# Two graph layers and routed experts on one core: node blocks laid from the back, block products in eight chunks, four chunks fetched by ScalarE, routing from unnormalised rows

## The chip, the cores and the metric

The kernel runs on one core of a Trainium2 chip. A core has TensorE (PE: matrix products, accumulated in PSUM), VectorE (DVE), ScalarE (ACT), GpSimd (POOL), SyncE (SP, which only issues transfers) and 16 DMA engines. Each engine runs its own instruction list in order; semaphores make one wait for another. The metric is the device time of the whole program in microseconds; lower is better. Times of one kernel differ by some tenths of a per cent from run to run.

## The reference

```python
N, D, R, E = 2500, 256, 8, 40000          # nodes, features, relations, edges (sorted by dst)
x = x + gnn(layernorm(x))                 # two relational layers, ReLU between them:
#   layer(h): agg[d] = sum over edges (s, d, r) of h[s] @ W[r];  agg + h @ self_w + b
x = x + ffn(layernorm(x))                 # 8 experts, top 1:
#   logits = ln(x) @ gate_w + gate_b;  probs = softmax(logits);  idx = argmax
#   pos = running count of idx;  kept = pos < C (391);  buf[idx, pos] = ln(x)
#   y = (relu(buf @ w1 + b1) @ w2 + b2)[idx, pos] * prob * kept
```

Layer normalisation has no scale and no shift, so a logit of a node is also (x @ gate_w - mean * column sums of gate_w) * inv_std + gate_b.

## The kernel before, in words

The 40000 edges are cut into 313 chunks of 128 edges. For each chunk, 128 rows of 256 features are fetched from a table in HBM (the layer's input) by the edges' sources; PE multiplies them with a one-hot matrix that DVE makes (L1138), which sums the rows by (relation, destination in a window of 14 nodes); DVE adds the sums into `accum` in SBUF (L1142). The edges are sorted by destination, so 16 chunks feed one block of 128 nodes. When a block's last chunk is in (`closes`), PE multiplies its sums by the eight relations' weights: 16 products of 128 x 256 (L810), beside two products for the self weights (L798) and one for the bias (L800).

All of it follows a written-out order in chunk numbers: `turn_after`, `self_after`, `w_steps_after` and `finish_after` say behind which chunk PE, ACT and DVE do a block's steps, and each engine's list is made by walking through the chunks. Before, the 16 products of a block are spread over 14 chunks. There are 20 blocks; the last holds 68 nodes, and its products and a part of those of the block ahead of it come after the last chunk.

Of each layer's 313 chunks POOL fetches 308 by one indirect DMA each into a ring of 20 buffers (L483). The five chunks in `SINGLE` are fetched by SP, row by row: it loads 8 indices into registers (L378) and issues 8 transfers of one row (L381), 16 times over. POOL may overwrite a ring buffer only after PE has used it (`claimed` and `summed`), so it can be up to some 16 chunks ahead of PE.

ACT copies turned blocks out of PSUM (L588), in layer 1 applies the ReLU (L593) and sends the block to the second table (L596), and clears `accum` (L606). Layer 2's first gather waits for all 20 blocks of that table. In layer 2 DVE adds the block to x instead (`add_block`, L1155) and takes its statistics.

Routing works in four batches of blocks, (0-6), (6-12), (12-16) and (16-20); the first three run inside layer 2, the last behind it. A batch: DVE turns the statistics into mean and inverse deviation (`norm_step`, a square root on ACT), normalises each block (L1057), PE turns the normalised block (L821), ACT copies it (L620), PE multiplies by the gate (L829), and DVE goes from logits to places (L1177 to L1228) with an exponential on ACT and a running count on PE (L837 to L841). POOL then scatters the batch's blocks to the experts' buffers (L518). SP loads them back (L433), and the eight experts follow.

Of the kernel before, what the change touches and what calls it, by code (L numbers as in the profile page):

```python
# [17 lines left out]
LAST = N - (NK - 1) * P  # L18
# [9 lines left out]
SUMS = 4  # L28
# [11 lines left out]
STEPS_OF = PER_BLOCK - 2  # L40
# [13 lines left out]
WINDOW_PASSES = -(-N // WIN)  # L54
# [3 lines left out]
BATCHES = ((0, 6), (6, 12), (12, 16), (16, 20))  # L58
# [15 lines left out]
def closes(b):  # L74

    return CHUNKS if b == NK - 1 else (NK - 1) * PER_BLOCK + 2 if b == NK - 2 else (b + 1) * PER_BLOCK + LATE


def opens(b):

    return (b - HELD) * PER_BLOCK + 2 * PER_BLOCK + EARLY


def turn_after(b):
    return min(b * PER_BLOCK + 8, CHUNKS - 5)


def self_after(b):
    return min(b * PER_BLOCK + 12, CHUNKS - 2)


def w_steps_after(b, u):

    first, slots = closes(b) + 2, STEPS_OF if b < NK - 2 else 8
    done = lambda v: min(W_STEPS, max(0, -(-(v - first) * W_STEPS // slots)))
# [11 lines left out]
def gated_at(j):  # L107
    return batch_at(j) + 9 + BATCHES[j][1] - BATCHES[j][0]
# [4 lines left out]
assert all(gated_at(j) + 14 < CHUNKS for j in EARLY_BATCHES)  # L113
assert all(finish_after(b) < opens(b + HELD) for b in range(NK - HELD))


def routing_chunk(j, step):

    a, g, rows = batch_at(j), gated_at(j), BATCHES[j][1] - BATCHES[j][0]
    before = (a + 1, a + 1, a + 2, a + 4, a + 4, a + 5)  # L120
    after = (g, g + 1, g + 3, g + 4, g + 5, g + 6, g + 7, g + 8, g + 11, g + 12, g + 13, g + 14)
    return (before + tuple(a + 6 + i for i in range(rows)) + after)[step]


def routing_steps(j):
    return range(18 + BATCHES[j][1] - BATCHES[j][0])


def build(nc, io, out):
    with ExitStack() as ctx:  # L130
# [27 lines left out]
        here = sb("here", [P, NK])  # L158
# [9 lines left out]
        gnn_bias = sb("gnn_bias", [1, 2, D])  # L168
        stats = sb("stats", [P, NK, 6])
# [12 lines left out]
        carry = sb("carry", [P, 2, EXPERTS])  # L182
        turned_rows = sb("turned_rows", [128, 2, H, P])
        turned_normed = sb("turned_normed", [128, 2, H, P])
        pass_sums = sb("pass_sums", [WIN, D])
        single = sb("single", [P, 2, D])
        single_src = sb("single_src", [1, len(SINGLE) * P], I32)
        slot_info = [sb(f"slot_info{v}", [SLOT_TILE, SLOT_TILES, 2], U32) for v in range(2)]
        w_raw = sb("w_raw", [128, FT * D * 2])
        w_hi, w_lo = sb("w_hi", [128, FT * D * 2], R32), sb("w_lo", [128, FT * D * 2], R32)  # L190
# [38 lines left out]
        def first_weights(w):  # L229
            return w[:, 0:2048].rearrange("p (h f) -> p h f", h=H)  # L230

        def second_weights(w):
            return w[:, 2048:4096].rearrange("p (t d) -> p t d", t=FT)
# [4 lines left out]
        def rows_of(b):  # L238
            return P if b < NK - 1 else LAST

# [3 lines left out]
        block_sum = [bank[2 + i][:, 0:D] for i in range(2)]  # L244
# [3 lines left out]
        before_bank = bank[0][:, NK * EXPERTS:NK * EXPERTS + 6 * EXPERTS].rearrange("p (k e) -> p k e", e=EXPERTS)  # L248


        edges_in, gate_in, bias_in, gnn_bias_in = sem("edges_in"), sem("gate_in"), sem("bias_in"), sem("gnn_bias_in")
        single_src_in = sem("single_src_in")
        x_in = [sem(f"x_in{i}") for i in range(4)]
# [5 lines left out]
        bias_turned, bias_copied = sem("bias_turned"), sem("bias_copied")  # L259
        var_ready, std_ready = sem("var_ready"), sem("std_ready")  # L260
# [284 lines left out]
        def _(act):  # L545
# [92 lines left out]
            for l in range(2):  # L638
                S, F = L[l], again[l]
                for u in range(CHUNKS):  # L640
# [11 lines left out]
                    if l == 1 and u == 60:  # L652
                        split_w1(0)
# [751 lines left out]
```

## Time and profile before

| what | value |
|---|---|
| three runs, median | 1052.8 us (1051.23 to 1054.91) |
| the profiled execution | 1051.07 us, span of its instructions 1049.3 us |
| layer 1, first to last gather issued | 31.7 to 417.1 us |
| layer 2, first to last gather issued | 437.8 to 824.4 us |
| last routing and dispatch | 844.7 to 868.1 us |
| experts | 874.9 us to the end |
| PE busy | 893.8 us (85% of the span) |
| POOL busy | 652.2 us (62%) |
| DVE busy | 587.7 us (56%) |
| ACT busy | 219.6 us (21%) |

The busy shares are means over stages with different limits. The chain of work that ended last is put together from PE (47%), POOL (21%), DMA (15%) and waits that the profile cannot attribute (13%); which of them decides is to be read in each stage. POOL's busy time leaves out what it spends between two gathers.

### The profile page before, as it was taken

How to read it: one execution, taken by the hardware profiler on the slowest of the kernel's cores; microseconds unless marked ns; L12 is line 12 of the kernel's file. 1: busy time of each engine (PE TensorE's matmuls, PEld its weight loads, DVE VectorE, ACT ScalarE, POOL GpSimd, SP SyncE). 2: the span in 40 equal slices, each digit the busy share in tenths (PEclk: the TensorE clock that was granted, in tenths of full speed). 3: DMA queues.
4: the chain of work that ended last, by engine and by line, in shares of the span. 5: the costliest groups of instructions: out<-in, count | busy, mean ns of one | idle time of the engine just before them, and what ended most of it. 6: DMA issues, size and time to landing. Idle time of an engine off the chain costs nothing.

```text
span 1049.3 us, 20350 instructions
## 1 busy us (share of the span) xinstructions
PE 893.8 (85%) x5192; PEld 770.5 (73%) x5192; DVE 587.7 (56%) x1733; ACT 219.6 (21%) x321; POOL 652.2 (62%) x695
## 2 busy tenths in 40 slices
PE   1597997998897999788899997989999946999992
PEld 1476786887776877676786786878777745999992
DVE  6744454454543644244475665455656423789994
ACT  4001111111111212101111121012112013566561
POOL 3677777777777777277777777777777720031223
PEclk9989899898998999869899999999999966999996
DMA  8334635435436444133434435434444412645630
GB/s 263 119 108 119 188 113 154 153 112 144 117 113 223 119 115 145 37 107 113 143 109 118 144 113 148 113 113 112 117 114 116 155 40 76 199 138 167 187 93 19
DMA packets 73909, 133.66 MB, mean 127 GB/s; under 512 B 18280, under 2 KB 49034, under 8 KB 73785
## 3 DMA queue, kind: packets, MB, share of 16 engines
q0 software_dynamic: 32784, 85.78, 28.5%
q1 hardware_dynamic: 35022, 40.89, 12.5%
q10 hardware_dynamic: 5979, 5.60, 1.6%
q8 instruction: 46, 0.75, 0.3%
q14 instruction: 78, 0.64, 0.2%
HBM read 113.09 MB, written 22.48 MB: 129 GB/s over the span
## 4 chain that ended last, share of the span: by engine, by line
PE 47%; POOL 21%; DMA 15%; issue 13%; DVE 3%; DVEq 1%; ACT 0%; SPq 0%; POOLq 0%; ACTq 0%
POOL ring L483 20%; PE bank L780 14%; DMA ring<-table,src_rows 13%; PE bank L810 12%; PE bank L935 5%; PE bank L936 4%; PE bank L937 4%; PE bank L798 2%; PE bank L800 2%; DMA rows<-in_x 1%; DVE accum L1142 1%; PE bank L829 1%; PE bank L959 1%; PE bank L944 1%; PE bank L821 1%
## 5 line engine op out<-in xcount | busy, mean ns | idle before, releaser
L483 POOL DMA_INDIRECT ring<-table,src_rows x616 | 586.6, 952 | 215.3 <-issue 197.9
L780 PEld LDWEIGHTS bank<-hot,ring 128*128 128x128 f32 x2464 | 365.2, 203 | 168.1 <-DMA ring<-table,src_rows 124.9
L780 PE MATMUL bank<-hot,ring 128*128 128x112 f32 x2464 | 406.7, 294 | 82.2 <-DMA ring<-table,src_rows 68.0
L1142 DVE TENSOR_TENSOR accum<-bank,accum 128x224 f32 x626 | 245.1, 392 | 367.0 <-PE bank L780 334.8
L810 PE MATMUL bank<-weights,accum 128*128 128x256 f32 x1280 | 378.3, 394 | 0.1
L810 PEld LDWEIGHTS bank<-weights,accum 128*128 128x128 f32 x1280 | 209.6, 197 | 7.4 <-DVE accum L1142 0.3
L1138 DVE TENSOR_SCALAR hot<-key_iota,key 128x112 f32<-128x112 f32 x626 | 181.8, 293 | 0.1
L530 POOL DMA_INDIRECT out<-y_out,slot_info x32 | 36.0, 1125 | 136.7 <-DVE y_out L1339 129.7
L606 ACT ACTIVATE accum<-empty_rows 128x2048 f32<-128x2048 f32 x37 | 70.8, 1914 | 188.4 <-PE bank L810 180.1
L588 ACT ACTIVATE turned_rows<-bank 128x256 f32<-128x256 f32 x40 | 15.4, 384 | 221.3 <-PE bank L789 204.5
L593 ACT ACTIVATE rows<-bank 128x256 f32<-128x256 f32 x20 | 7.7, 385 | 246.6 <-PE bank L810 246.6
L935 PE MATMUL bank<-slot_hi,w_hi 128*128 128x392 f32 x128 | 44.8, 350 | 1.2 <-DVE slot_lo L1345 1.2
L798 PE MATMUL bank<-weights,turned_rows 128*128 128x256 f32 x160 | 43.7, 398 | 1.1 <-DVE rows L1155 1.1
L936 PE MATMUL bank<-slot_lo,w_hi 128*128 128x392 f32 x128 | 44.5, 348 | 0.0
L935 PE MATMUL bank<-mid_hi,w_hi 128*128 128x392 f32 x128 | 44.4, 347 | 0.0
L937 PE MATMUL bank<-slot_hi,w_lo 128*128 128x392 f32 x128 | 44.4, 347 | 0.0
L936 PE MATMUL bank<-mid_lo,w_hi 128*128 128x392 f32 x128 | 43.6, 341 | 0.0
L937 PE MATMUL bank<-mid_hi,w_lo 128*128 128x392 f32 x128 | 43.5, 340 | 0.0
L709 ACT ACTIVATE mid_full<-bank,bias_cols 128x392 f32<-128x392 f32 x64 | 37.7, 589 | 23.0 <-PE bank L937 23.0
L798 PEld LDWEIGHTS bank<-weights,turned_rows 128*128 128x128 f32 x160 | 31.8, 201 | 6.0 <-issue 1.5
L518 POOL DMA_INDIRECT dispatched<-rows,slot_to x20 | 19.9, 997 | 22.8 <-DVEq L1228 17.0
L1355 DVE TENSOR_TENSOR mid_lo<-mid_full,mid_hi 128x784 fp32r<-128x784 f32 x32 | 31.2, 976 | 2.4
(162 smaller groups left out, 627.6 us busy)
## 6 DMA issues: line engine op xcount, KB each, us to landing
single<-table SPq DMA_DIRECT2D x1280, 1.0 KB
w_raw<-in_L_ffn_w SPq DMA_DIRECT2D x16, 1024.0 KB, 6.2
ring<-table,src_rows POOLq DMA_INDIRECT x616, 2.8
dispatched<-empty_rows SPq DMA_DIRECT2D x16, 393.5 KB
weights<-in_L_gnn_W SPq DMA_DIRECT2D x4, 1024.0 KB, 7.5
slot_rows<-dispatched SPq DMA_DIRECT2D x8, 392.0 KB
slot_res<-dispatched SPq DMA_DIRECT2D x8, 392.0 KB
table<-rows ACTq DMA_DIRECT2D x19, 128.0 KB
```

What stands on the lines that cost most here:

```text
L483: pool.indirect_dma_start(ring[:, q, :], None, table[l], bass.IndirectOffsetOnAxis(ap=src_rows[:, c:c + 1], axis=0),).then_inc(L[l]["slot" ...
L530: pool.indirect_dma_start(out, bass.IndirectOffsetOnAxis(ap=slot_info[v][:, j, 0:1], axis=0), y_out[v][:, j, :], None, bounds_check=N - 1, ...
L606: nc.scalar.activation(accum[:, :, :, held(b)].rearrange("c h r n -> c (h r) n"), zeros[:, None, 0:P].to_broadcast([128, H * R, P]), ACT.C ...
L709: nc.scalar.activation(mid_full[:, t, :], bank[t % 2][:, 0:SLOTS], ACT.Relu, bias=bias_cols[:, bass.ds(e * FT + t, 1)]).then_inc(mid_out, 1)
L780: last = nc.tensor.matmul(chunk_sum[c % SUMS][:, h, :], rows_in[:, h * 128:(h + 1) * 128], hot[:, c % HOTS, :], start=True, stop=True)
L798: nc.tensor.matmul(block_sum[b % 2], turned_rows[:, b % 2, h, :], weights[l][:, h, R, :], start=(h == 0), stop=False)
L810: ins = nc.tensor.matmul(block_sum[b % 2], accum[:, h, r, held(b)], weights[l][:, h, r, :], start=False, stop=(w == W_STEPS - 1))
L935: nc.tensor.matmul(to, hi, x_hi, start=first, stop=False)
L936: nc.tensor.matmul(to, hi, x_lo, start=False, stop=False)
L937: return nc.tensor.matmul(to, lo, x_hi, start=False, stop=last)
L1138: V.tensor_scalar(hot[:, u % HOTS, :], key_iota[:, :], key[:, bass.ds(column, 1)], None, ALU.is_equal).then_inc(S["hot"], 1)
L1142: return V.tensor_tensor(at, chunk_sum[u % SUMS].rearrange("c h (r n) -> c h r n", r=R), at, ALU.add)
```

## The change

What it does, in the order of a pass through the program:

- Blocks are counted from the back: the first block holds 68 nodes (its first 60 rows are zero), the others 128. Each block but the last now closes 7 chunks earlier (`AHEAD`), block 18 at chunk 299 where it closed at 306.
- A block's 16 products stand in 8 chunks, two behind each, and `turn_after` and `self_after` move ahead of the block. Behind the last chunk only block 19's products are left. Block sums have three PSUM banks (two before), chunk sums three (four before).
- Four chunks, 77, 151, 225 and 299 (`BY_ACT`), go from POOL to ACT, which issues two one-row transfers behind each of 64 chunks; POOL gathers 304 chunks a layer. SP and ACT load 32 indices at a time. SP's chunks stand four earlier.
- The bias product is split into two single-pass products of a high and a low half.
- Routing: PE turns x itself as soon as a block is added, ACT copies it, PE multiplies it by the gate; DVE corrects the logits by mean, column sums and inverse deviation. The blocks are normalised later, only ahead of the dispatch. The third batch is (12-17), the last (17-20). Small activations switch ACT's function table ahead of the last square root and exponential.

```diff
-SUMS = 4
+SUMS = 3
+AHEAD = BEFORE * PER_BLOCK // P          # BEFORE = 60: AHEAD = 7
-STEPS_OF = PER_BLOCK - 2
+STEPS_OF = 8
-SINGLE = (62, 122, 182, 242, 302)
-GATHERED = tuple(c for c in range(CHUNKS) if c not in SINGLE)
+SINGLE = (58, 118, 178, 238, 298)
+BY_ACT = (77, 151, 225, 299)
+GATHERED = tuple(c for c in range(CHUNKS) if c not in SINGLE + BY_ACT)
-INDICES = 8
+INDICES = 32
+AT_ONCE = 2
-BATCHES = ((0, 6), (6, 12), (12, 16), (16, 20))
+BATCHES = ((0, 6), (6, 12), (12, 17), (17, 20))
 def closes(b):
-    return CHUNKS if b == NK - 1 else (NK - 1) * PER_BLOCK + 2 if b == NK - 2 else (b + 1) * PER_BLOCK + LATE
+    return CHUNKS if b == NK - 1 else (b + 1) * PER_BLOCK - AHEAD + (LATE if b < NK - 2 else LATE - 2)
 def finish_after(b):
-    return closes(b) + PER_BLOCK
+    return closes(b) + 2 + STEPS_OF
+def added_after(b):
+    return finish_after(b) + 1
 def batch_at(j):
-    return finish_after(BATCHES[j][1] - 1) + 2
+    return added_after(BATCHES[j][1] - 1)
...
-        block_sum = [bank[2 + i][:, 0:D] for i in range(2)]
+        block_sum = [bank[i][:, 0:D] for i in (2, 3, 7)]
...
+            def fetch_rows(l, i, p0):                                       # ACT
+                if p0 == 0:
+                    act.wait_ge(L[l]["table_in"], (6 if l == 0 else NK) * 16)
+                    if i >= 2:
+                        act.wait_ge(L[l]["summed"], BY_ACT[i - 2] + 1)
+                if p0 % INDICES == 0:
+                    act.load(registers, act_src[p0:p0 + 1, i, :])
+                for p in range(p0, p0 + AT_ONCE):
+                    row = act.snap(registers[p % INDICES], min_val=0, max_val=N - 1)
+                    act.dma_start(act_single[p:p + 1, i % 2, :], table[l][bass.ds(row, 1), :])\
+                       .then_inc(act_single_in[i % 2], 16)
...
                 for u in range(CHUNKS):
+                    for i, c in enumerate(BY_ACT):
+                        first = BY_ACT[i - 1] + 2 if i else 4
+                        if 0 <= u - first < P // AT_ONCE:
+                            fetch_rows(l, i, (u - first) * AT_ONCE)
...
-                        if u == gated_at(j) + 1:
+                    for k in range(NK - 1) if l == 1 else ():
+                        if u == added_after(k) + 1:
+                            take_x(k)
...
-                for b in range(NK - 2, NK):                                 # PE
-                    for u in range(CHUNKS, CHUNKS + 2 * PER_BLOCK):
-                        for w in w_steps_after(b, u):
-                            weight_step(S, l, b, w)
+                for w in range(W_STEPS):
+                    weight_step(S, l, NK - 1, w)
...
                 if step == 0:                                               # DVE, routing
-                    V.tensor_tensor(lgs[0], gate_bank[:, k0:k1, :], gate_b[:, None, :].to_broadcast(wide), ALU.add)
+                    V.tensor_tensor(lgs[1], gate_sum[:, None, :].to_broadcast(wide), along(mean[1][:, k0:k1]), ALU.mult)
+                    dve.drain()
+                    V.tensor_tensor(lgs[0], gate_bank[:, k0:k1, :], lgs[1], ALU.subtract)
+                elif step == 1:
+                    dve.drain()
+                    V.tensor_tensor(lgs[0], lgs[0], along(inv_std[1][:, k0:k1]), ALU.mult)
+                    dve.drain()
+                    V.tensor_tensor(lgs[0], lgs[0], gate_b[:, None, :].to_broadcast(wide), ALU.add)
```

The end of layer 1 on PE, before, from the last turning (L789) on; L780 are chunk sums, L810 block products, L798 and L800 the last block's self and bias products:

```order
L789 MATMUL bank<-ident,rows 128x128 x2
L780 MATMUL bank<-hot,ring 128x112 x2
L810 MATMUL bank<-weights,accum 128x256 x2
...
L798 MATMUL bank<-weights,turned_rows 128x256 x2
L800 MATMUL bank<-gnn_bias,ones 128x256
L780 MATMUL bank<-hot,ring 128x112 x2
L810 MATMUL bank<-weights,accum 128x256 x24
```

The same end in the changed kernel, where L858 is the turning, L846 are chunk sums (`until_experts` holds the single-row chunks), L880 block products, L867 to L870 the self and bias products:

```order
L858 MATMUL bank<-ident,rows 128x128 x2
L846 MATMUL bank<-hot,ring 128x112 x2
L846 MATMUL bank<-hot,until_experts 128x112 x4
L846 MATMUL bank<-hot,ring 128x112 x2
L867 MATMUL bank<-weights,turned_rows 128x256 x2
L869 MATMUL bank<-gnn_hi,ones_r 128x256
L870 MATMUL bank<-gnn_lo,ones_r 128x256
L846 MATMUL bank<-hot,ring 128x112 x2
L880 MATMUL bank<-weights,accum 128x256 x2
...
L846 MATMUL bank<-hot,ring 128x112 x8
L880 MATMUL bank<-weights,accum 128x256 x16
```

The last self product has moved from behind chunk 311 to behind chunk 300, block 18's products stand behind chunks 301 to 308, the four sums of chunks 309 to 312 follow bare, and 16 products instead of 24 come after the last chunk.

ACT's list in the middle of layer 1, before: one block's ReLU, its transfer to the table, the clearing, the next turned rows, and the next ReLU.

```order
L593 ACTIVATE rows<-bank 128x256 [waits w_done_0]
L596 DMA table<-rows 128x256 [waits evicted_0]
L606 ACTIVATE accum<-empty_rows 128x16x128 [waits w_done_0]
L588 ACTIVATE turned_rows<-bank 128x256 [waits self_done_0,turned_0]
L593 ACTIVATE rows<-bank 128x256 [waits w_done_0]
```

The same in the changed kernel, with one-row transfers (L694), the register step ahead of each (L693) and a load of indices (L691):

```order
L635 ACTIVATE rows<-bank 128x256 [waits w_done_0]
L638 DMA table<-rows 128x256 [waits evicted_0]
L648 ACTIVATE accum<-empty_rows 128x16x128 [waits w_done_0]
L693 ISA
L694 DMA until_experts<-table 1x256
...
L630 ACTIVATE turned_rows<-bank 128x256 [waits self_done_0,turned_0]
...
L691 TENSOR_LOAD until_experts
```

Between two blocks there now stand 32 pairs of L693 and L694 and one load of 32 indices; the block's own four instructions are the same.

DVE's list behind the last chunk of layer 2 in the changed kernel: the last block's sum (L1245) and statistics, the last step of the inverse deviation (L1138), the six steps to the shifted logits (L1263 to L1275), the first normalised block (L1142):

```order
L1245 TENSOR_TENSOR rows<-rows,bank 128x256
L1247 BN_STATS stats<-rows 128x6
...
L1138 RECIPROCAL norms<-norms 128x3
L1263 TENSOR_TENSOR lg<-gate_sum,norms 128x24
L1265 TENSOR_TENSOR lg<-bank,lg 128x24
L1268 TENSOR_TENSOR lg<-lg,norms 128x24
L1270 TENSOR_TENSOR lg<-lg,gate_b 128x24
L1273 TENSOR_REDUCE tok<-lg 128x3
L1275 TENSOR_TENSOR lg<-lg,tok 128x24
L1142 TENSOR_SCALAR rows<-rows,norms 128x256
```

Before, four normalised blocks (L1057), PE's and ACT's turning of each and the gate came between the reciprocal (L1053) and three steps to the shifted logits (L1177 to L1182).

## Rows read from the trace of the kernel before

**Rows 1.** Busy time by engine (and instructions), granted clock, DMA share, two stretches and both layers.

```profile
320.00:360.00 40.00, 36.22 (x218) 31.82 (x218) 19.51 (x65) 4.77 (x6) 30.24 (x33) 0.91 0.58 187
440.00:480.00 40.00, 35.86 (x160) 28.49 (x161) 18.08 (x60) 0.77 (x2) 30.25 (x33) 0.72 0.38 107
31.70:418.10 386.40, 342.05 (x1977) 284.82 (x1978) 193.07 (x645) 47.78 (x55) 292.69 (x308) 0.95 0.46 135
437.80:825.40 387.60, 351.85 (x2096) 295.33 (x2097) 221.42 (x776) 55.54 (x64) 293.93 (x308) 0.95 0.42 119
```

**Rows 2.** Two lines, gathers and VectorE's offset load: count, min/median/max ns, first and last start.

```profile
L483 POOL DMA_INDIRECT ring<-table,src_rows x616: 942/949/2135, 31.7 to 824.4; - x154
...
L1260 DVEq TENSOR_LOAD <-off_i x64: 1060/1904/5087, 36.7 to 827.5; - x64
```

**Rows 3.** Timeline (start, duration, engine, line) from layer 1's last gather on.

```profile
417.12 0.95 POOL L483 DMA_INDIRECT ring<-table,src_rows  x1 [0.30 <-issue]
420.23 0.59 PE L780 MATMUL bank<-hot,ring 128*128 128x112 f32 x4
420.66 1.04 PE L810 MATMUL bank<-weights,accum 128*128 128x256 f32 x4
423.66 10.54 PE L810 MATMUL bank<-weights,accum 128*128 128x256 f32 x48
434.23 0.39 ACT L593 ACTIVATE rows<-bank 128x256 f32<-128x256 f32 x1 [4.19 <-PE bank L810]
437.81 0.95 POOL L483 DMA_INDIRECT ring<-table,src_rows  x1 [19.74 <-issue]
```

**Rows 4.** The page's DMA issues: gathers, median us from issue to landing.

```profile
ring<-table,src_rows POOLq DMA_INDIRECT x616, 2.8
```

**Rows 5.** Timeline of layer 2's end.

```profile
824.44 0.94 POOL L483 DMA_INDIRECT ring<-table,src_rows  x1 [0.30 <-issue]
834.14 10.54 PE L810 MATMUL bank<-weights,accum 128*128 128x256 f32 x48
844.71 0.42 DVE L1155 TENSOR_TENSOR rows<-rows,bank 128x256 f32<-128x256 f32 x1 [5.97 <-PE bank L810]
845.13 0.99 POOL L518 DMA_INDIRECT dispatched<-rows,slot_to  x1 [0.30 <-issue]
```

**Rows 6.** Timeline of the last batch's routing and dispatch, up to the first expert.

```profile
848.27 0.18 DVE L1053 RECIPROCAL norms<-norms 128x4 f32<-128x4 f32 x1
848.52 1.38 DVE L1057 TENSOR_SCALAR rows<-rows,norms 128x256 f32<-128x256 f32 x4
855.03 0.19 DVE L1177 TENSOR_TENSOR lg<-bank,gate_b 128x32 f32<-128x32 f32 x1 [5.12 <-PE bank L829]
855.55 0.19 DVE L1182 TENSOR_TENSOR lg<-lg,tok 128x32 f32<-128x32 f32 x1
861.23 0.19 DVE L1216 TENSOR_TENSOR lg<-bank,picked 128x32 f32<-128x32 f32 x1 [2.44 <-PE bank L841]
863.13 0.98 POOL L518 DMA_INDIRECT dispatched<-rows,slot_to  x1 [17.02 <-DVEq L1228]
867.00 1.13 POOL L518 DMA_INDIRECT dispatched<-rows,slot_to  x1 [0.30 <-issue]
```

**Rows 7.** SyncE's timeline: the row fetches of one chunk.

```profile
108.99 67.66 SPq L381 DMA_DIRECT2D single<-table  x128
```

**Rows 8.** Three lines, index loads, one-row transfers of SyncE and of ScalarE: min/median/max ns.

```profile
L378 SPq TENSOR_LOAD <-single_src x160: 688/786/3456, 37.0 to 782.8; - x160
...
L381 SPq DMA_DIRECT2D single<-table x1280: 224/225/495, 37.9 to 787.1; - x183
...
L551 ACTq DMA_DIRECT2D w_raw<-in_src x2: 304/306/308, 3.5 to 3.8; - x2
```

**Rows 9.** ScalarE's groups in layer 1, 60 to 380 us: count, busy us, mean ns, idle before.

```profile
L606 ACT ACTIVATE accum<-empty_rows 128x2048 f32<-128x2048 f32 x16 | 30.6, 1914 | 6.7 <-ACT rows L593 6.7
L593 ACT ACTIVATE rows<-bank 128x256 f32<-128x256 f32 x16 | 6.2, 385 | 206.7 <-PE bank L810 206.7
```

More of the change, by code:

```diff
@@ L17 @@
 NK = -(-N // P)
-LAST = N - (NK - 1) * P
+BEFORE = NK * P - N
 H = D // 128
@@ L627, in route @@
             def route(j, nth=0):
+                for k in range(*BATCHES[j]):
+                    if nth or k == NK - 1:
+                        take_x(k, nth)
                 square_root(j, nth)
-                for k in range(*BATCHES[j]):
-                    take_normed(k, nth)
+                nc.scalar.activation(other_table[:, :], ones[0:1, 0:1], ACT.Exp)
                 exponentials(j, nth)
@@ L787, in turn @@
                     pe.wait_ge(S["cols_in"], nth * NK + b)
+                taken = NK if nth else turned_until(turn_after(b) - 1)[1]
+                if S is L[1] and taken:
+                    pe.wait_ge(x_taken, taken)
                 for h in range(H):
@@ L843, in tokens_before, with sum_gate @@
                     .then_inc(before_ready, 1)
+            def sum_gate():
+                pe.wait_ge(gate_in, 2 * 16)
+                for h in range(H):
+                    last = nc.tensor.matmul(gate_sum_bank, ones[:, :], gate_w[:, h, :], start=(h == 0), stop=(h == H - 1))
+                last.then_inc(gate_summed, 1)
             def route(j, nth=0):
@@ L847, in route @@
                 for k in range(k0, k1):
-                    turn_normed(k, nth)
-                    if k > k0:
-                        gate(k - 1, nth)
+                    if nth or k == NK - 1:
+                        turn_x(k, nth)
+                        if nth and k > k0:
+                            gate(k - 1, nth)
                 gate(k1 - 1, nth)
@@ L861, in sum_group @@
                     pe.wait_ge(S["hot"], chunks + (u + 1))
-                    pe.wait_ge(S["added"], chunks + (u + 1 - SUMS))
+                    pe.wait_ge(S["added"], chunks + max(u + 1 - SUMS, 0))
                     sum_chunk(S, u, ring[:, u, :])
@@ L926, in _ @@
                         self_step(S, l, b, 1)
-                        nc.tensor.matmul(block_sum[b % 2], ident[:, :], ring[:, b, :], start=False, stop=True)\
+                        nc.tensor.matmul(block_sum[b % len(block_sum)], ident[:, :], ring[:, b, :], start=False, stop=True)\
                             .then_inc(S["w_done"], 1)
@@ L1058, in normalise @@
                                        ALU.subtract, ALU.mult)
-            for k in range(NK):
+            for k in (*range(1, NK), 0):
                 x_arrived(k)
@@ L1274, in _ @@
                     if l == 1:
-                        for b in range(NK - 2):
-                            if c == finish_after(b) + 2:
+                        for b in range(NK - 1):
+                            if c == added_after(b):
                                 add_block(S, b)
```

307 lines of the change are left out of this document (179 added, 128 removed).

## Prediction

> **What bounds the kernel now.** I read the busy times by stretch first, then the gathers' own line, then the timeline at the three places where the stretch changes: the end of layer 1, the end of layer 2, the last routing. The reader is to see three things.
>
> Inside a layer POOL's issuing sets the pace. Layer 1's 308 gathers start from 31.74 to 417.12 us, layer 2's from 437.81 to 824.44 [rows 2, 3, 5]: 385.4 and 386.6 us for 307 steps, 1.257 us each, 0.95 of it the instruction and 0.30 a pause that nothing releases. Two 40 us stretches hold 33 gathers each although PE's granted clock is 0.91 in one and 0.72 in the other, and the DMA engines are busy 0.58 and 0.38 [rows 1]. So neither PE nor the transfers slow POOL. PE, at 342 of 386 us, has room, but not much.
>
> At the two layer ends PE decides. After layer 1's last gather (417.12, call it I) PE still runs 24 block products (48 records, each product two) from 423.66 to 434.20, 0.44 us each; then come the ReLU, a transfer, and layer 2's first gather at 437.81 [rows 3]. After layer 2's last gather (824.44) the same 24 products end at 844.68, I + 20.2, and VectorE adds the last block at 844.71 [rows 5].
>
> From there a chain of short steps decides: inverse deviation, normalised rows, turning, gate, logits, running count, and four scatters from 863.13 to 867.00 [rows 6]. The experts behind it don't change.
>
> **The change, part by part.** The sum is made against the profiled execution, 1051.07 us, 1.7 below the median of 1052.8.
>
> *Gathers.* Four chunks a layer leave POOL: 4 x 1.257 = 5.0 us a layer, as long as POOL stays the slowest. They now cost ScalarE 512 one-row transfers a layer. SP shows the price of such rows: 128 in 67.66 us, 0.529 each, with one load of 8 indices (0.786 us) per 8 rows [rows 7, 8]. Without the loads it is (67.66 - 16 x 0.786)/128 = 0.430. One load of 32 costs between 0.786 and four times that, so a row costs 0.455 to 0.528; ScalarE's own one-row issues take 0.306 us where SP's take 0.225 [rows 8], so the upper end is 0.61. I take 0.50, nearest to SP's row. ScalarE's own work in layer 1 is 1.91 + 2 x 0.385 + 0.34 for the table transfer and about 0.4 ahead of the clearing [rows 9], 3.4 us a block or 15.8 us per 74 chunks (the distance of two `BY_ACT` chunks). With 128 rows at 0.50 that is 80 us of the 90 us (74/313 of 381) in which 74 chunks pass. It fits; it would be full at 0.58. What waits behind a late ScalarE: in layer 2 PE's gate product stands one chunk behind the turning that ScalarE must copy, and behind the gate stand all further chunk sums. PE's lateness reaches POOL only after 16 chunks, 20 us, so inside a layer it is covered by the ring; at a layer's end it is not.
>
> *Products in eight chunks.* Nothing is added. A chunk sum takes PE 0.43 us (start to start) and two products 0.88 [rows 3], 1.31 against POOL's 1.257: half a microsecond lost over eight chunks, regained in the next eight, which carry only sums, turnings, self products and gates, some 6 of 10 us. The price can be the clock. In 440 to 480 us, the start of layer 2 with bare chunk sums, the granted clock was 0.72, that is, for more than half of the stretch the lower of the two levels, 1.2 GHz [rows 1]. Four bare chunks now stand ahead of the last 16 products. If all 16 ran at 1.2 GHz that would cost 7.0 us at each end; if none, 0. I take 1.0 at each, nearer to nothing, since both ends ran at 0.44 a product before.
>
> The Trainium skill, "TensorE: Matmul & The Clock Gate", section "HAM oscillation", says that matmul bursts with transfer waits between them find the clock thrown back at burst after burst. The dip at layer 2's start agrees; a dip inside each block is not shown here, as products were spread over 14 of 16 chunks. By that rule both ends would pay more, the second rival.
>
> *Turn of the layers.* Before, the end of the products was I + 17.1 (434.20). Now the last gather lands at I + 2.8 [rows 4], its sum and its add take 0.43 + 0.39, and VectorE's load of ten offsets (1.9 us median [rows 2]) falls behind chunk 309 in both kernels and delays the last three adds a little: products start at I + 4.6. The ends of that are I + 4.0 with nothing late, and I + 6.5 as before (423.66). 16 x 0.44 = 7.0 and 1.0 for the clock end them at I + 12.6. Gain 4.5. The 3.6 us from ReLU to gather (434.23 to 437.81) stay.
>
> *End of layer 2.* The same with `add_block` of block 18 between VectorE's last adds: 0.42, a drain and the statistics, 1.5 us. Start I + 6.1 (at worst I + 9.7, as before), end I + 14.1 against 20.2. Gain 6.1.
>
> *Last routing.* Before, from the last block's add (844.71) to the shifted logits (855.55 + 0.19) 11.0 us passed, of which the inverse deviation was done after 3.7 (848.45) [rows 5, 6]. Now PE's turning, ScalarE's copy and the gate run beside the statistics, and six steps follow at 0.26 each (855.03 to 855.55 is two of them): 3.7 + 0.1 + 1.55 = 5.35. Gain 5.7. One normalised block, 0.35 (1.38 for four), stands in the exponential's shadow of 0.3 and costs perhaps 0.25; the running count has four products where it had five, 2.44 us before [rows 6], gain 0.45. Three scatters instead of four: 1.29. Together 7.2. What is late next is POOL itself: 17 scatters of 1.29 behind its last gather keep it until I + 23.2; the places are ready at I + 14.1 + 12.5 = 26.6. So it is free by 3 us.
>
> *Edits at nothing.* The split bias products are shorter than one of full precision; PE isn't the bound where they stand, and without that cover they would gain. One chunk bank less: PE seldom runs three ahead of VectorE, and the ring covers it. SP's earlier chunks and larger loads end well ahead of need. At the start the partial block moves from last to first, with the same bytes and the same waits: 0, within 0.5. VectorE's extra steps ahead of the first sums are covered by POOL's lead.
>
> Sum: 5.0 + 4.5 + 5.0 + 6.1 + 7.2 = 27.8, less 1.0 for PE arriving late at the ends, 26.8. 1051.1 - 26.8 = 1024.3; with the 1.7 to the median, **1026 us**.
>
> **The rivals.**
>
> *ScalarE too slow: slower.* If a row costs ScalarE more than about 0.62 us, its 128 rows and own work outlast the 90 us of 74 chunks by 5 us four times a layer; PE, waiting for its gates and turned rows, could win back 7 us in the 22 chunks behind the last fetch, and the rest, 13 a layer, eats the gain. From there on it is slower: at 0.65 each round runs over by 8.9, a layer by 29 after the recovery, 58 in all: 1084 us. Against it: SP's 0.53, and the 0.08 us by which ScalarE's issue is longer. 4%.
>
> *Faster, but the ends stay long.* PE comes late to both ends, because a row costs ScalarE 0.58 to 0.61 or because the products run at the lower level: 3 to 7 us at each end, 1032 to 1040, say 1036. For it: PE's small room, the dip in [rows 1], and layer 2's end, where PE was late before. 20%.
>
> *The gathers are bound by their transfers.* Then moving rows to another queue saves nothing of the 10.0: 1036 us. Against it: 33 gathers at DMA shares of 0.58 and 0.38 alike [rows 1]. 5%. The Trainium skill, "DMA: Bandwidth & Descriptors", section "Issuing engines are not separate DMA queues", states that transfers from all issuing engines share the same 16 DMA engines, and that a second issuer saves issue time alone. It is POOL's issue time that the rows show as the pace.
>
> *No change at all.* Late arrivals and clock together give back 24 to 30 us. 2%.
>
> **How the numbers follow.** The forecast's own case, 69%, is 1026 with 1020 to 1032: the clock at the ends between 0 and 3 each, products starting at the early end or 2 us later. A measurement can tell about 0.3%, 3 us, from no change. The range of 8 in 10, 1018 to 1039, adds most of the second and third rivals above; below, it adds a few microseconds for costs not bounded here. Faster 0.94 (first case and the rivals at 1036), the same 0.02, slower 0.04.
>
> **What the profile after would show.** Gathers still 1.25 to 1.26 us apart, 304 in some 381 us a layer: else the first or third rival. ScalarE's one-row transfers about 0.5 us apart, and no PE wait on the copied x of more than a microsecond or two. 16 products behind the last chunk, starting 4 to 6 us after the last gather, at 0.44 us each; if 0.88, the second rival. From the last gather of layer 1 to the first of layer 2 about 16 us where it was 20.7. From the last add of a block to the first of three scatters 12.5 us where it was 18.4, with POOL idle ahead of it; were POOL still scattering batch three there, the last term is wrong. The forecast is wrong if a layer's 304 gathers take over 390 us or an end gains less than 2 us.

## The result and the profile after

The changed kernel takes 1064.8 us (median of 4 runs, 1062.70 to 1067.67), the kernel before beside it 1052.3: ratio 1.0119, 95% interval [1.0087, 1.0152]. It is 1.2% slower, clear of the noise, where 1026 was forecast. The profiled execution took 1063.44 us; its span of 1061.7 is 12.4 us longer than the span before.

Busy times by stretch first (us, busy time and instructions of PE, PE's weight loads, DVE, ACT and POOL, granted clock, DMA share, GB/s), where [rows 1] stood before: the start of layer 2, two stretches of its middle, both layers.

```profile
440.00:480.00 40.00, 38.05 (x195) 31.91 (x194) 18.68 (x63) 2.95 (x4) 30.25 (x33) 0.82 0.40 112
640.00:680.00 40.00, 37.28 (x203) 32.90 (x202) 17.62 (x61) 4.13 (x4) 28.78 (x31) 0.84 0.38 108
680.00:720.00 40.00, 34.98 (x168) 30.80 (x169) 19.71 (x76) 6.58 (x10) 24.01 (x27) 0.74 0.35 99
31.90:412.90 381.00, 338.29 (x2011) 295.47 (x2012) 193.54 (x647) 47.40 (x57) 288.45 (x304) 0.96 0.47 137
432.40:832.40 400.00, 358.65 (x2055) 314.52 (x2056) 213.65 (x755) 54.28 (x65) 290.04 (x304) 0.89 0.40 115
```

Layer 1 does what was forecast: its 304 gathers start within 379.9 us (31.97 to 411.90). Layer 2's take 398.9 (432.47 to 831.41), 12.3 more than 308 took before. In 680 to 720 us POOL issues 27 gathers where the stretches of [rows 1] had 33, and the granted clock is 0.74. What POOL waited for in layer 2 (us in total, times, longest), before and after:

```profile
POOL ring L483 <- PE bank L780: 7.9, 26, 0.3
```

```profile
POOL ring L517 <- PE bank L846: 23.8, 25, 6.0
```

PE now holds up POOL, through a full ring, by up to 6 us at a time.

The turn of the layers in the timeline (start, duration, engine, line; idle time before and what ended it), beside [rows 3]:

```profile
411.90 0.95 POOL L517 DMA_INDIRECT ring<-table,src_rows  x1 [0.30 <-issue]
...
415.96 0.39 DVE L1232 TENSOR_TENSOR accum<-bank,accum 128x224 f32 x1 [2.48 <-PE bank L846]
...
417.59 10.22 PE L880 MATMUL bank<-weights,accum 128*128 128x256 f32 x32 [2.06 <-DVE accum L1232]
...
427.85 0.38 ACT L635 ACTIVATE rows<-bank 128x256 f32<-128x256 f32 x1 [12.53 <-PE bank L880]
...
432.47 0.94 POOL L517 DMA_INDIRECT ring<-table,src_rows  x1 [19.62 <-issue]
```

From last to first gather 20.57 us, where 20.69 passed before. The products start 1.1 us later than forecast (I + 5.7). They take 10.2 us instead of 8.0, because the first seven run at the lower level of the clock, to 423.7 us (0.85 each; the other nine 0.43). ReLU to gather takes 4.6 instead of 3.6; what brings that is open.

The end of layer 2 and the last routing, beside [rows 5, 6]:

```profile
831.41 0.94 POOL L517 DMA_INDIRECT ring<-table,src_rows  x1 [0.30 <-issue]
...
855.02 0.44 PE L892 MATMUL bank<-ident,rows 128*128 128x128 f32 x2 [2.91 <-DVE rows L1245]
...
856.02 0.39 DVE L1232 TENSOR_TENSOR accum<-bank,accum 128x224 f32 x1 [0.25 <-PE bank L846]
...
856.47 8.86 PE L880 MATMUL bank<-weights,accum 128*128 128x256 f32 x32
...
865.37 0.42 DVE L1245 TENSOR_TENSOR rows<-rows,bank 128x256 f32<-128x256 f32 x1 [8.95 <-PE bank L880]
...
870.09 0.18 DVE L1275 TENSOR_TENSOR lg<-lg,tok 128x24 f32<-128x24 f32 x1
...
877.13 0.98 POOL L554 DMA_INDIRECT dispatched<-rows,slot_to  x1 [22.79 <-DVEq L1321]
```

PE is far behind POOL when the gathers end: the last sum is added at 856.02, 24.6 us behind the last gather (10.0 before), the products end 33.9 us behind it (865.33; 20.2 before). The routing behind it is as short as forecast: from the add (865.37) to the shifted logits (870.09 + 0.18) 4.9 us, where it was 11.0, and to the first scatter 11.8, where it was 18.4.

What PE waited for from layer 2's first gather to just behind its last products (us in total, times, longest), before:

```profile
PE bank L780 <- DMA ring<-table,src_rows: 30.8, 37, 6.4
PE bank L780 <- DVE accum L1142: 5.1, 6, 2.1
PE bank L837 <- DVE picked L1211: 1.3, 2, 0.8
PE bank L798 <- DVE rows L1155: 1.1, 1, 1.1
```

and after:

```profile
PE bank L892 <- DVE rows L1245: 21.2, 19, 2.9
PE bank L846 <- DMA ring<-table,src_rows: 11.9, 9, 7.5
PE bank L846 <- DVE accum L1232: 6.4, 7, 1.7
PE bank L900 <- ACT turned_x L662: 4.7, 4, 1.9
PE bank L908 <- DVE picked L1304: 4.4, 3, 1.7
```

This pair of answers is the heart of the case. Waiting for a gather is spare time: 30.8 us before, 6.4 of it ahead of the first sum; of the 11.9 now, 7.5 lie there. Now PE waits 21.2 + 4.7 + 4.4 = 30.3 us for answers to its own work (a block's sum by VectorE, ScalarE's copy of the turned block, the picks), where it was 1.3 + 1.1 = 2.4 before. The waits for VectorE's chunk sums hardly differ (5.1 and 6.4).

One block of the middle shows how the waits bite. ScalarE's timeline (ACTq are transfers that it issues):

```profile
638.87 10.18 ACTq L694 DMA_DIRECT2D until_experts<-table  x26
654.13 1.92 ACT L648 ACTIVATE accum<-empty_rows 128x2048 f32<-128x2048 f32 x1 [16.24 <-PE bank L880]
...
655.95 0.36 ACT L630 ACTIVATE turned_rows<-bank 128x256 f32<-128x256 f32 x1
657.54 0.94 ACTq L694 DMA_DIRECT2D until_experts<-table  x2
658.58 0.38 ACT L662 ACTIVATE turned_x<-bank 128x256 f32<-128x256 f32 x1 [2.27 <-issue]
```

From 655.2 to 657.4 stands its load of 32 indices, by line:

```profile
L691 ACTq TENSOR_LOAD <-until_experts x1: 2146/2146/2146, 655.2 to 655.2; - x1
```

PE at the same time:

```profile
656.41 0.41 PE L892 MATMUL bank<-ident,rows 128*128 128x128 f32 x2 [0.79 <-DVE rows L1245]
656.66 0.60 PE L846 MATMUL bank<-hot,ring 128*128 128x112 f32 x4
659.11 0.81 PE L900 MATMUL bank<-gate_w,turned_x 128*128 128x8 f32 x4 [1.86 <-ACT turned_x L662]
659.77 2.03 PE L846 MATMUL bank<-hot,ring 128*128 128x112 f32 x8
661.59 1.94 PE L867 MATMUL bank<-weights,turned_rows 128*128 128x256 f32 x4
...
664.18 2.90 PE L846 MATMUL bank<-hot,ring 128*128 128x112 f32 x12
```

PE turned the block at 656.4 and came to its gate one chunk later; ScalarE was in the index load, then issued two rows, then copied. PE waited 1.86 us, and behind it two chunks' sums take 2.03 us where the same sums took 1.04 at 653.93: the lower level, through the bare chunks of this block and into the next products. The load came every 16 chunks at this place, four times (634.0, 655.2, 679.5, 703.7 us); from the second to the third a block took 24.3 us, where 16 gathers take 20.1.

### The profile page after: what moved, and what is told of

It is laid out like the page before. It is cut to its first block, busy times and chain, and to the rows that moved or that the text cites. A ratio compares the mean times of both kernels' runs of the same rounds, so it can differ in the third digit from the quotient of the medians.

```text
span 1061.7 us, 23375 instructions
## 1 busy us (share of the span) xinstructions
PE 897.6 (85%) x5196; PEld 800.5 (75%) x5196; DVE 589.1 (55%) x1748; ACT 217.0 (20%) x325; POOL 643.8 (61%) x687
## 3 DMA queue, kind: packets, MB, share of 16 engines
q1 hardware_dynamic: 35084, 40.89, 12.4%
## 4 chain that ended last, share of the span: by engine, by line
PE 53%; POOL 15%; issue 12%; DMA 9%; DVE 6%; DVEq 3%; ACTq 1%; ACT 0%; SPq 0%; POOLq 0%
PE bank L846 17%; PE bank L880 16%; POOL ring L517 14%; DMA ring<-table,src_rows 7%; PE bank L1020 4%; PE bank L1021 4%; PE bank L1022 4%; DVE accum L1232 2%; PE bank L867 2%; DVEq L1364 1%; PE bank L900 1%; DMA rows<-in_x 1%; PE bank L869 1%; PE bank L1044 1%; PE bank L1029 1%
## 5 line engine op out<-in xcount | busy, mean ns | idle before, releaser
L517 POOL DMA_INDIRECT ring<-table,src_rows x608 | 578.5, 951 | 230.2 <-issue 197.5
L846 PE MATMUL bank<-hot,ring 128*128 128x112 f32 x2432 | 389.1, 295 | 60.5 <-DMA ring<-table,src_rows 45.8
L846 PEld LDWEIGHTS bank<-hot,ring 128*128 128x128 f32 x2432 | 359.9, 206 | 104.7 <-DMA ring<-table,src_rows 62.8
L880 PE MATMUL bank<-weights,accum 128*128 128x256 f32 x1280 | 347.9, 398 | 2.1 <-DVE accum L1232 2.1
L880 PEld LDWEIGHTS bank<-weights,accum 128*128 128x128 f32 x1280 | 231.0, 200 | 22.5 <-DVE accum L1232 2.2
L867 PE MATMUL bank<-weights,turned_rows 128*128 128x256 f32 x160 | 51.6, 454 | 1.4 <-ACT turned_rows L630 1.0
L554 POOL DMA_INDIRECT dispatched<-rows,slot_to x20 | 19.8, 988 | 28.6 <-DVEq L1321 22.8
L867 PEld LDWEIGHTS bank<-weights,turned_rows 128*128 128x128 f32 x160 | 33.0, 229 | 5.4 <-issue 2.0
L1460 DVE CAST mid_hi<-mid_full 128x784 fp32r<-128x784 f32 x32 | 19.0, 593 | 15.6 <-ACT mid_full L775 15.6
```

What stands on the lines that cost most here:

```text
L517: pool.indirect_dma_start(ring[:, q, :], None, table[l], bass.IndirectOffsetOnAxis(ap=src_rows[:, c:c + 1], axis=0),).then_inc(L[l]["slot" ...
L846: last = nc.tensor.matmul(chunk_sum[c % SUMS][:, h, :], rows_in[:, h * 128:(h + 1) * 128], hot[:, c % HOTS, :], start=True, stop=True)
L867: nc.tensor.matmul(block_sum[b % len(block_sum)], turned_rows[:, b % 2, h, :], weights[l][:, h, R, :], start=(h == 0), stop=False)
L880: ins = nc.tensor.matmul(block_sum[b % len(block_sum)], accum[:, h, r, held(b)], weights[l][:, h, r, :], start=False, stop=(w == W_STEPS - 1))
```

## The experiments

Each was timed in rounds beside the kernel before on the same chip (before: 1051.0 to 1051.9 us). "Lag" is VectorE's sum of a chunk behind POOL's issue of its gather. Times at the lower clock are counted from single records (a chunk sum's above 318 ns, a product's above 500; 275 and 379 at the upper level): stretches of layer 2 with three or more such records in a row, from the first one's start to the last one's end. There are 4 of them in the kernel before, 39 us, and 11 in the changed one, 82 us. The traces hold one execution of each kernel; where it was not near the median, its time stands beside its rows.

**The two suspects by themselves, in the kernel before.** `e4_before_packed`:

```diff
-STEPS_OF = PER_BLOCK - 2
+STEPS_OF = 8
```

> The kernel before with one number changed: the 16 products of a block laid over 8 chunks instead of 14; the gate's place, the fetches and everything else as before. Theory P: the clock falls in the bare half of every block, the lag of layer 2 grows past 15 us, its gathers stall and the time is 1060 to 1070 us. Theory O: no index load stands ahead of a copy here, so nothing changes: 1050 to 1055 us.

1052.0 us, ratio 1.0004 [0.9988, 1.0020]. Packing by itself costs nothing, though the lower clock comes in 10 stretches of layer 2 instead of 4 (57 us of it instead of 39; profiled execution 1055.4 us). `e7_before_wait`, on PE in layer 2:

```diff
+                    for b in range(NK - 2) if l == 1 else ():
+                        if c == finish_after(b) + 3:
+                            pe.wait_ge(S["evicted"], b + 1)
```

> The kernel before with one thing added: in layer 2 TensorE waits, one chunk after a block's sum was handed to VectorE, until that sum is done (18 times); no work is added. Theory G: 18 waits of 0.7 to 0.9 us, about 14 of the 25 us that TensorE had to spare in layer 2 (it waited 9.5 us for gathers and VectorE in the 120 us from 640 to 760, six blocks): the lag after each rise falls more slowly, layer 2 ends 12 to 20 us behind the last gather instead of 10, time 1053 to 1060 us. Theory P or O: nothing changes, 1050 to 1053 us.

1051.4 us, 1.0000 [0.9984, 1.0016]: a miss. The waits are there (13.2 us) and are paid from the spare time. `e8_before_packed_wait` has both edits.

> The kernel before with the products over 8 chunks and the same 18 waits. The packing alone moved nothing (ratio 1.0004). Theory G: packing and waits together take all that TensorE had to spare: the lag passes 15 us, time 1058 to 1068 us, as the changed kernel. If neither the waits nor the two together do anything (1050 to 1054 us), the round trip to VectorE is not the cause, and the one to ScalarE or the routing is left.

1061.7 us, 1.0100 [1.0070, 1.0130]. Two edits that each cost nothing cost 10 us together. What PE waited for there:

```profile
PE bank L780 <- DVE rows L1158: 16.0, 10, 3.8
PE bank L780 <- DMA ring<-table,src_rows: 14.5, 15, 6.3
PE bank L780 <- DVE accum L1145: 13.3, 16, 2.2
```

The spare has gone from 30.8 to 14.5 us, the lag at layer 2's end is 18.1 us instead of 10.0, and the products end 29.5 us behind the last gather instead of 20.2. So the changed kernel's late end of layer 2 is reproduced in the old one, without ScalarE's fetches. Its longer gathers are not: they take 385.5 us here (386.6 before). Nor does this loss need more of the lower clock than packing alone brings: it comes in 8 stretches, 51 us, against 10 and 57.

**The same two, taken back in the changed kernel.** `e1_spread`:

```diff
-STEPS_OF = 8
+STEPS_OF = 13                  # blocks 0 to 16; the last three keep 8
```

> The changed kernel with the 16 products of a block laid over 13 chunks again instead of 8 (the last three blocks as they were); the gate follows five chunks later, everything else is kept, ScalarE's fetches too. Theory P (packing: eight chunks with two products each and then eight with none; in the bare half TensorE loses its clock, and what it loses it never makes up): the lag of the sums stays under 12 us through layer 2, its gathers take 381 us instead of 398.9, the sums end about 8 us behind the last gather instead of 24.6, and the time is 1063.4 - 18 - 16 = about 1029 us. Theory O (order on ScalarE: the load of 32 indices and the row fetches stand ahead of the copy that the gate waits for, so TensorE waits in every block and loses its clock): the index loads are where they were, so the lag still passes 15 us and the time stays at 1055 to 1066 us.

1040.7 us, 0.9888 [0.9855, 0.9920]: 24 us back, between the times of the two theories. POOL does not stall any more (304 gathers in 381.0 us). But the lag still reaches 20 us behind the first routing batch, where PE waits 3.5 us for its picks, and stands at 20.2 at the end. `e3_gate_later`:

```diff
-                        if c == added_after(k) + 1:
+                        if c == added_after(k) + (3 if k < NK - 2 else 1):
                             turn_x(k)                  # take_x on ACT likewise
-                        if c == added_after(k) + 2:
+                        if c == added_after(k) + (5 if k < NK - 2 else 2):
                             gate(k)
```

> The changed kernel with the turning of a finished block's rows two chunks later and its gate three chunks later on TensorE (ScalarE's copy between them moves with the first), so that TensorE reaches neither before what it waits for is there; nothing else is changed. Theory O: the waits of 0.8 and 1.9 us of each block go, the clock stays up, layer 2's lag stays under 12 us and the time is 1029 to 1037 us. Theory P: these waits were only a part; the lag still passes 15 us, the time is 1055 to 1064 us.

1050.9 us, 1.0003 [0.9980, 1.0025]: between the two theories, 14 us back. With the products still in eight chunks PE now waits 18.4 us for VectorE's chunk sums (6.4 before this edit); why these come later is not shown. `e5_spread_later` has both, and the picks' products two chunks later (PE waits for a block's sum 5.6 us in all, never for picks).

> The changed kernel with the products over 13 chunks, and with every wait of TensorE for an answer to its own work put farther off: a block's rows are turned three chunks and gated five chunks after their sum (one and two before), the products that count a batch's picks stand three chunks after the picks (one before). ScalarE's fetches stay. Theory G (round trips: the gate of every block, moved into the loop right behind the sum, makes TensorE wait 0.7 to 0.9 us for VectorE and up to 1.9 us for ScalarE per block, and 2.3 to 3.5 us per batch; that is as much as it had to spare, so it never catches up again): the lag of layer 2 stays under 12 us, its gathers take 381 us, the sums end about 8 us behind instead of 20.2, time 1040.7 - 12 = about 1028 us. Theory P (the bare chunks cost the clock, and the spreading was what helped): no further gain over the kernel with the products spread, 1037 to 1043 us.

1038.3 us, 0.9885 [0.9860, 0.9911]: the time that theory P gave. Yet the lag is under 13 us until chunk 297, and rises only there to 18: behind waits of 2.5 and 3.1 us for the last two blocks of the loop, whose steps had not been moved.

**ScalarE's fetches.** `e2_no_act` (`BY_ACT = ()`), and `e6_spread_later_no_act`, which is `e5_spread_later` with the same edit:

> The changed kernel with no chunk fetched by ScalarE: POOL gathers 308 chunks of each layer, as before the change; the packing into eight chunks is kept. Theory O: with ScalarE's list clear the gate no longer waits, the lag stays under 12 us; layer 1 is 5 us longer (307 steps of 1.257), layer 2 takes 386 us instead of 398.9 and ends 10 us behind instead of 24.6: 1063.4 + 5 - 13 - 15 = about 1040 us. Theory P: the bare half of each block is still there, the lag still passes 15 us in layer 2, and the time is 1060 to 1070 us.

> The same kernel (products over 13 chunks, waits farther off), and no chunk fetched by ScalarE. Theory G: ScalarE's fetches do no harm once nothing waits close behind them, so without them each layer is four gathers longer: 5 us each, 1028 + 10 = about 1038 us. Theory O (the fetches delay what ScalarE does for TensorE, wherever it stands): the lag is smaller without them, and the time is within 3 us of the kernel with them, or lower.

1054.6 us, 1.0027 [1.0008, 1.0047], and 1045.2 us, 0.9946 [0.9925, 0.9967]. Without the fetches the changed kernel is 10 us faster, although layer 1 is 5 us longer; that lies between the two theories. Where the gate stands far off, the kernel is 7 us slower without them. There the fetches shorten the gathers by 4.8 us in layer 1 and 4.3 in layer 2, near the forecast of 5.0 each; their place in ScalarE's list did harm, as the next run shows. `e15_after_fetch_last` is the changed kernel with the call moved, nothing else:

```diff
                 for u in range(CHUNKS):
-                    for i, c in enumerate(BY_ACT): ...      # fetch_rows
                     ...                                     # copies, clears, routing
+                    for i, c in enumerate(BY_ACT): ...      # fetch_rows
```

> The changed kernel with one thing moved: within each step of ScalarE's list the load of indices and the row fetches stand behind the copies, clears and routing functions of that step instead of ahead of them. Theory O says what this is worth: between 620 and 735 us the index load of 2.14 us stood right ahead of the copy that the gate waits for, TensorE waited 1.8 to 1.9 us there at every block and ran at the lower clock behind it, and POOL's gathers stalled (about 16 us in this stretch); these waits go, layer 2's gathers take 383 to 388 us instead of 398.9, time 1046 to 1054 us. If packing and the wait for VectorE's sum alone bring the lower clock (theory G without ScalarE), the blocks between 620 and 735 us stay at 24 us and the time at 1059 to 1066 us.

1049.7 us, 0.9985 [0.9964, 1.0005]: 15 us back. The two stretches, as above (profiled execution 1043.9 us):

```profile
640.00:680.00 40.00, 37.69 (x244) 33.69 (x244) 22.83 (x76) 5.13 (x6) 30.21 (x33) 1.00 0.41 117
680.00:720.00 40.00, 33.78 (x196) 28.93 (x195) 24.36 (x97) 8.27 (x10) 30.43 (x32) 0.91 0.42 117
```

33 and 32 gathers, clock 1.00 and 0.91 where it was 0.84 and 0.74; PE's wait for the copy is gone from its list inside the loop, while it still waits 17.3 us there for blocks' sums.

**The banks.** `e11_four_sums`: four banks for chunk sums, two for block sums.

> The changed kernel with four banks for the sums of chunks and two for the sums of blocks again, as before the change (three and three in the changed kernel). Theory S: with three TensorE may run only three chunks ahead of VectorE, and that is what keeps it from catching up: the lag shrinks and the time is 1045 to 1055 us. Theory G: TensorE waited for VectorE's sums 6.4 us in the whole of layer 2, so little changes: 1060 to 1068 us.

1066.9 us, 1.0132 [1.0103, 1.0161]. Four banks for chunk sums do not help; as the two numbers were changed together, the part of each is not shown.

**The ends, and VectorE's loads.** `e9_ends` is `e5_spread_later` with block 17's turning 4 and its gate 10 chunks behind the sum, block 18's between the last block's products.

> The kernel with products over 13 chunks and the waits farther off, and the last two blocks of the loop treated likewise: block 17's rows are turned four and gated ten chunks after their sum (one and two before), block 18's between the products of the last block, behind its 4th and its 12th (ahead of them before). Theory G: the waits of 2.5 us at 801.5 and of 3.1 us at 828.2, and the half clock behind them (802.1 to 815.6, 829.8 to 832.5), go; layer 2 ends about 9 us behind the last gather instead of 17.7, time 1038.3 - 8 = about 1030 us. Rival: the work only moves behind the last sum and the clock falls there for another reason; 1035 to 1040 us.

1036.2 us, 0.9860 [0.9833, 0.9888], lag at the end 12.3: 2 us instead of 8, the rival's time. The last products now waited 4.6 us for VectorE, whose load of ten offsets at chunk 310 took 3.2 us. `e10_ends_offsets` sets `OFFSETS = 15`:

> The same kernel with VectorE's loads of the offsets taken 15 at a time instead of 10, so that the last load of a layer stands at chunk 300 and none at chunk 310, three chunks ahead of the end. If that load (2.48 us of waiting ahead of the third last sum at the turn of the layers, 2.7 us at the end) is what put the last products 1.1 us later than forecast, both ends gain 1 to 1.5 us: 2 to 3 us under the kernel it is compared with, about 1027 us. If the sums are late there for another reason: the same time within 2 us.

1043.4 us, 0.9920 [0.9886, 0.9954]: 7 us worse, the most telling miss, though its runs scatter (1035.9 to 1052.6 us). Its loads, and those of `e13_before_offsets16` (count, min/median/max ns, first and last start), where [rows 2] had a median of 1904:

```profile
L1369 DVEq TENSOR_LOAD <-off_i x42: 1541/3386/6221, 38.2 to 820.6; - x42
```

```profile
L1260 DVEq TENSOR_LOAD <-off_i x40: 1095/1099/1341, 36.6 to 822.0; - x40
```

Sixteen words take 1.10 us, fifteen mostly 3.39. `OFFSETS = 16` was tried in three places: on `e9_ends` (`e12_ends_offsets16`), on the kernel before (`e13_before_offsets16`), on the changed kernel (`e14_after_offsets16`).

> The kernel with products over 13 chunks, waits farther off and the last two blocks treated likewise, with VectorE's offsets loaded 16 at a time. In the traces so far a load of 10 words takes 1.06 us at every second turn and 2.30 at the others; a load of 15 takes 1.55 at every fourth and 3.39 at the three others, which fits a fast load where the first word lies on a 16-byte boundary. Theory A (the place of the first word decides): all 20 loads of a layer are fast, about 1.7 us each, 33 us of loads in a layer instead of 54; TensorE's waits for VectorE's sums in layer 2 (10.7 us) shrink, the wait of 4.6 us ahead of the last products goes with the load at chunk 310, time 1036.2 - 4 = about 1032 us. Rival L (the length decides, and one in some is quick for another reason): loads of 3.5 us, waits of 3 us behind them as with 15 words, and 1043 us or more.

> The kernel before with the offsets loaded 16 at a time, nothing else. Theory A: loads of about 1.7 us; layer 2 ends some 8 us behind the last gather instead of 10, since no load stands at chunk 310; 1047 to 1051 us. Rival L: loads of 3.5 us, TensorE waits behind them, 1054 to 1062 us.

> The changed kernel with the offsets loaded 16 at a time, nothing else. If VectorE's loads were what TensorE waited for at the gate (0.8 to 2.5 us for the block's sum), the lag of layer 2 stays under 15 us and the time falls to 1040 to 1050 us. Theory G: the waits of the gate come from its standing one chunk behind the sum and are there with short loads too; 1055 to 1065 us.

1028.2 us, 0.9800 [0.9771, 0.9829]; 1048.5 us, 0.9975 [0.9954, 0.9995]; 1046.8 us, 0.9958 [0.9937, 0.9979]. The old kernel gains 2.5 us, the changed one 18, which is the time of its first theory. Yet its stretch from 632 to 714 us keeps the waits of 0.79 and 1.8 us in each block (4.3 in the first) and the lower clock behind them, and its gathers take 399.4 us: the loads set what happened at the ends, not in the middle. The turn of the layers in `e14_after_offsets16` (profiled execution 1050.0 us) shows it:

```profile
416.26 7.17 PE L880 MATMUL bank<-weights,accum 128*128 128x256 f32 x32 [0.71 <-DVE accum L1232]
423.48 0.39 ACT L635 ACTIVATE rows<-bank 128x256 f32<-128x256 f32 x1 [7.21 <-PE bank L880]
427.31 0.94 POOL L517 DMA_INDIRECT ring<-table,src_rows  x1 [14.29 <-issue]
```

Its last gather is at 412.07: products at I + 4.2, all at the upper clock, 15.2 us from layer to layer.

`e16_best_fetch_last` adds the order of `e15_after_fetch_last` to the fastest kernel:

> The fastest kernel so far (products over 13 chunks, waits farther off, the last two blocks likewise, offsets 16 at a time) with the fetches behind in the same way. Its gates stand two chunks behind the copy and wait 2.5 us in all of layer 2, in four places: up to 2 us less than 1028.2, so 1025 to 1029 us. Theory O at its strongest (the order on ScalarE still costs clock here): 1020 to 1025 us.

1029.3 us, 0.9769 [0.9726, 0.9811], not to be told from `e12_ends_offsets16`. Both beat the kernel before by about 2%, and so the changed kernel by some 3% (1.0119 to 0.98). In `e12_ends_offsets16` layer 2 reads (profiled execution 1023.8 us):

```profile
427.70:809.90 382.20, 349.47 (x2132) 296.36 (x2133) 223.70 (x786) 58.14 (x69) 289.62 (x304) 0.96 0.42 121
```

304 gathers within 381.1 us, lag at the end 8.0, lower clock for 26 us instead of 82.

## Why the prediction was wrong

The five terms of the sum came out at 5.5, 0.1, -12.3, -13.7 and 7.4 us, together -13.0; the span grew by 12.4.

*Layer 1's gathers* (5.0) and *the last routing* (7.2): right, 5.5 and 7.4 (from the products' end to the first expert 22.8 us, 30.2 before). *A row on ScalarE* (0.50): right; 0.40 from issue to issue and 2.25 us of load per 32 make 0.47. ScalarE was not full: the rows ahead of the clearing at 654.1 us were issued by 649.1, and it then waited for PE.

*Layer 2's gathers* (5.0) came out at -12.3, *its end* (6.1) at -13.7. The step that failed is the one on what stands behind a late ScalarE: "PE's lateness reaches POOL only after 16 chunks, 20 us, so inside a layer it is covered by the ring". A ring covers a lateness that is made up again; here it grew to a lag of 31 us at 708 us, in the middle of the layer. With it failed the term of 1.0 us "for PE arriving late at the ends": the last products of layer 2 started 25.1 us behind the last gather (856.47) where 6.1 was forecast. The text had the wait's place (the gate one chunk behind the turning, all chunk sums behind the gate) and gave it no price, because the duration of a row was under its limit. But a wait needs no full engine: the order of ScalarE's list was enough, one load of 2.1 us ahead of one copy, and moving the fetches behind the copies brought the gathers to 382.3 us. The wait for VectorE's block sum, 21.2 us in all, was not seen; in the kernel before the turning stood far behind the sum.

*Products in eight chunks*: "half a microsecond lost over eight chunks, regained in the next eight". By itself that held (ratio 1.0004). Together with waits it did not (ratio 1.0100). In the changed kernel eight of the 11 stretches at the lower clock begin within 3 us behind a wait for an answer, the other three behind waits for gathers; not every wait has one behind it. At the lower level the bare chunks regain nothing: by an estimate from the rows above (2.90 us for three sums, where two took 1.04), the 6 of 10 us of work that they hold become nearly 12. The clock had been priced at the ends only. What part of the loss is the clock's and what the waits' no run separates. The rule of "HAM oscillation" in the Trainium skill ("TensorE: Matmul & The Clock Gate"), bursts with waits between them, was cited for the ends and set aside inside a block because no trace showed it. The trace after shows that pattern there (11 stretches, 82 us, against 4 and 39), but mostly behind waits for other engines, of 2.9 us at most, where the page's example has longer waits for transfers.

*The turn of the layers* (4.5) came out at 0.1. The step that failed is "VectorE's load of ten offsets (1.9 us median [rows 2]) falls behind chunk 309 in both kernels and delays the last three adds a little": that load took 2.5 us, PE waited behind it and ran its products partly at the lower clock.

```profile
L1364 DVEq TENSOR_LOAD <-off_i x1: 2495/2495/2495, 413.1 to 413.1; - x1
```

The start came 1.1 us late, the clock cost 3.2 where 1.0 was taken, and 1.0 was lost behind the ReLU. With loads of 1.1 us, the only edit of `e14_after_offsets16`, the step comes out as forecast, 15.2 us where the text said about 16. A median over two kinds of loads (1.06 and 2.30 in turn) is a duration that no load has.

*The rivals.* The slower one had the right engine and the wrong mechanism: ScalarE too slow instead of wrongly ordered, and it priced no case in which PE, 342 of 386 us busy, becomes the pace. The causes overlap: edited one at a time in the changed kernel, they return 24 (packing), 18 (loads, which the change had left as they were), 15 (ScalarE's order) and 14 us (the gate's distance), 71 in all, of 37 that there are to the best kernel. What part each has in the forecast's error can't be added up, and isn't claimed.

## What to carry to other kernels

Before moving a step close behind what it waits for, write down how long the engine waits for things from outside: that is about all its spare, and round trips to other engines are paid from it (here 30.8 us, of which 6.4 lay ahead of the first sum, against 30.3 us of round trips). An in-order list makes every instruction ahead of a copy part of that copy's latency, so put prefetches behind the answers others wait for. Edits that cost nothing singly should be tried in pairs where both draw on the same spare.

## What was not expected of the hardware

VectorE's loads of words from SBUF into registers: 10 words mostly took 1.06 and 2.30 us in turn, 15 words 1.55 at every fourth load and 3.39 at the others, 16 words 1.10 at nearly every load; 32 words on ScalarE mostly 2.1 to 2.3. A first word on a 16-byte boundary would fit the turns (the loads stand 40, 60 and 64 bytes apart); that this place alone decides is not shown, since 16 words are faster than 15 at their best.
